# Gated cross-attention with a ternary feed-forward: the load of x is issued two moves earlier in SyncE's queue

### What does this kernel compute?

```python
def reference(x, ctx_768, mask_BxS2_bf1, g_xattn, g_ffn, ...):   # x: 128 x 128 x 256, ctx: 128 x 128 x 192, f32
    def _L0_xattn_ref(x, context, context_mask, Wq, Wk, Wv, Wo):
        q = (x @ Wq).reshape(B, N, HEADS, hd).transpose(0, 2, 1, 3)          # 16 heads of 16
        k = (context @ Wk).reshape(B, M, HEADS, hd).transpose(0, 2, 1, 3)
        v = (context @ Wv).reshape(B, M, HEADS, hd).transpose(0, 2, 1, 3)
        scores = jnp.einsum('bhid,bhjd->bhij', q, k) * scale
        scores = jnp.where(context_mask[:, None, None, :], scores, max_neg)
        attn = jax.nn.softmax(scores, axis=-1)
        out = jnp.einsum('bhij,bhjd->bhid', attn, v)
        return out.transpose(0, 2, 1, 3).reshape(B, N, DIM) @ Wo
    def _L0_ffn_ref(x, W1, b1, W2, b2):
        h = jax.nn.gelu(jnp.einsum('bsd,fd->bsf', x, _ternary(W1)) + b1, approximate=False)
        return jnp.einsum('bsf,df->bsd', h, _ternary(W2)) + b2
    x = x + jnp.tanh(g_xattn[0]) * _L0_xattn_ref(_layernorm(x), ctx_768, ...)
    x = x + jnp.tanh(g_ffn[0]) * _L0_ffn_ref(_layernorm(x), ...)
    return x
```

### What does the change do?

In even groups `sp_group` issues the load of x, with its wait on `ln_ready`, after the moves for batch 1 of the next group and ahead of the move of the maxima of batch 0 of the next group. Before, it was the last thing in the group. It takes place in the even groups with at least six groups left, 29 in all. Nothing else changes.

```diff
@@ sp_group @@
             move_max(sp, g, 1, max_b1)
             if left >= 1:
                 move_qk(sp, g.after(1), 1, split1, scored_before)
+            if g.parity == 0 and left >= 6:
+
+                sp.wait_ge(ln_ready, x_past)
+                load_x(sp, g.half + 3)
             if left >= 1:
                 move_max(sp, g.after(1), 0, max_b0)
             if left >= 2:
                 move_qk(sp, g.after(2), 0, split2, scored_b0)
-            if g.parity == 0 and left >= 6:
-
-                sp.wait_ge(ln_ready, x_past)
-                load_x(sp, g.half + 3)
```

### What does the profiler show before the change?

How to read it: one execution, slowest core, us unless ns; L and a number is a source line. 1 busy time by engine, 2 the same in 40 slices (tenths; PEclk the granted TensorE clock), 3 DMA queues, 4 the chain that set the end, 5 groups by cost and what they waited for, 6 DMA issues and landing times.

```text
span 1503.3 us, 52891 instructions
## 1 busy us (share of the span) xinstructions
PE 1341.9 (89%) x18085; PEld 1000.7 (67%) x18085; DVE 1255.4 (84%) x2998; ACT 969.0 (64%) x1683; POOL 838.0 (56%) x1233
## 2 busy tenths in 40 slices
PE   2789999999999999999999999789999999999998
PEld 1567777777777777777777777556666666666665
DVE  6688888888888888888888888878888888888886
ACT  2577777777777777777777777455555555555553
POOL 7478878878878878888887886511111111111110
PEclk9799999999999999999999999879999999999999
DMA  2644444444444444444444444300101001001011
GB/s 69 104 110 104 106 115 105 101 118 107 98 116 106 102 116 103 103 108 112 103 104 118 105 100 84 94 4 31 40 28 42 28 28 42 28 28 42 28 42 43
DMA packets 155728, 118.99 MB, mean 79 GB/s; under 512 B 22320, under 2 KB 155440, under 8 KB 155696
## 3 DMA queue, kind: packets, MB, share of 16 engines
q1 hardware_dynamic: 137840, 102.30, 27.5%
q10 hardware_dynamic: 17856, 16.26, 4.7%
HBM read 32.53 MB, written 16.78 MB: 33 GB/s over the span
## 4 chain that ended last, share of the span: by engine, by line
PE 46%; DVE 17%; DMA 14%; issue 13%; ACTq 5%; ACT 4%; POOL 1%; DVEq 1%; SPq 0%; POOLq 0%
DMA qk_rows<-smaxT 13%; PE bank L1225 13%; PE bank L1254 6%; PE bank L1255 6%; PE bank L382 6%; DVE smax L904 6%; PE bank L353 5%; ACTq L230 4%; PE bank L310 3%; DVE y L1212 2%; DVE v L895 2%; PE bank L451 2%; DVE attn L936 2%; PE bank L440 2%; ACT hid L1236 2%
## 5 line engine op out<-in xcount | busy, mean ns | idle before, releaser
L1065 POOL TENSOR_TENSOR prob<-prob 128x512 f16<-128x512 f32 x512 | 533.9, 1043 | 161.0 <-ACT prob L657 148.9
L657 ACT ACTIVATE prob<-bank,masks 128x512 f32<-128x512 f32 x512 | 352.2, 688 | 145.8 <-PE bank L420 142.9
L904 DVE TENSOR_REDUCE smax<-bank 128x4 f32<-128x512 f32 x512 | 345.9, 681 | 108.3 <-PE bank L382 108.3
L1319 POOL TENSOR_TENSOR xres<-xres,b2g 128x1024 f32 (+1 forms) x32 | 75.4, 2356 | 430.5 <-ACT yln L1189 413.4
L1236 ACT ACTIVATE hid<-bank,b_sb 128x512 f32<-128x512 f32 x256 | 175.8, 687 | 211.5 <-PE bank L1225 205.1
L1241 DVE TENSOR_TENSOR hidl<-hid 128x512 f16<-128x512 f32 x256 | 225.6, 881 | 80.5 <-ACT hid L1236 79.6
L1225 PE MATMUL bank<-y,w1T 128*128 128x512 f16 x1024 | 264.6, 381 | 28.8 <-DVE y L1212 27.6
L1254 PE MATMUL bank<-w2T,hid 128*128 128x256 f16 x1024 | 237.4, 273 | 0.8 <-ACT w2T L1165 0.8
L1255 PE MATMUL bank<-w2T,hidl 128*128 128x256 f16 x1024 | 237.3, 273 | 0.0
L382 PE MATMUL bank<-qk_rows 64*128 64x128 f16 x2048 | 203.7, 221 | 21.4 <-DMA qk_rows<-smaxT 17.2
L440 PE MATMUL bank<-v,prob 128*128 128x32 f16 x2048 | 213.3, 181 | 3.7 <-POOL prob L1065 2.9
(11 more groups left out here) (116 smaller groups left out, 2594.2 us busy)
## 6 DMA issues: line engine op xcount, KB each, us to landing
qk_rows<-qk SPq DMA_DIRECT2D x260, 128.0 KB, 3.4
xres<-in_x_dram SPq DMA_DIRECT2D x32, 512.0 KB, 4.1
qk_rows<-qk SPq DMA_DIRECT2D x256, 64.0 KB, 2.8
out_dram<-ystage SPq DMA_DIRECT2D x32, 512.0 KB, 2.9
qk_rows<-qk ACTq DMA_DIRECT2D x124, 128.0 KB, 3.6
ctx_sb<-in_ctx_dram SPq DMA_DIRECT2D x64, 192.0 KB, 3.8
qk_rows<-smaxT SPq DMA_DIRECT2D x128, 16.0 KB
w_raw<-in_L_ffn_W_dram SPq DMA_DIRECT2D x2, 1024.0 KB, 6.8
```

What stands on the lines that cost most here:

```text
L657: act.activation(prob[u][:], st_bank[u % 2][:], ACT.Exp, bias=0.0, scale=masks[g.parity][:, 2 + b:3 + b]).then_inc(exp_done, 1)
L904: dve.tensor_reduce(smax[:, b, u * UH:(u + 1) * UH], sm_bank[u % 2][:].rearrange("p (h j) -> p h j", h=UH), AX.X, ALU.max).then_inc(max_ta ...
L1065: pool.tensor_tensor(prob[u][:].bitcast(F16)[:, 0::2], prob[u][:], prob[u][:].bitcast(BF16)[:, 1::2], ALU.subtract).then_inc(prob_split, 1)
```

### What were the times without the change?

| what | before |
|---|---|
| time, median of 3 runs (lowest to highest) | 1505.34 us (1505.0 to 1511.6) |
| time of the profiled execution | 1505.34 us |
| its span in the profile | 1503.3 us |
| TensorE, busy share | 89% |
| VectorE, busy share | 84% |
| ScalarE, busy share | 64% |
| GpSimd, busy share | 56% |
| moved by DMA | 118.99 MB, mean 79 GB/s |
| chain that ended last, largest line | DMA qk_rows<-smaxT, 13% of the span |

### What happened to the run time?

Run time went up by 5.7%.

The changed kernel takes 1593.46 us (1590.68 to 1598.86), the kernel before 1507.14 us in the same comparison: ratio 1.0573, 95% interval 1.0534 to 1.0612. That is 86 us slower, where 9 us were forecast and 23 us called the worst.

The account below looks back on a forecast made before the run. The prediction took a loop through several engines as the bound, its longest step the 3.40 us transfer of the row maxima. 29 x 0.3 = 9 us more, with nothing given back, took 1505 us to 1514 us, between 1503 and 1528 us.

Parts of the forecast that it names:

- The direction and the place: Transfer of the row maxima in even groups of the attention stage: slower 0.56, same 0.40, faster 0.04.
- a small collision in the DMA engines: Load of x meeting moves from ScalarE's queue ahead of the maxima in 29 even groups: 29 x 0.3 = 9 us more.
- SyncE's queue is not held up: SyncE in even groups: free at about 611.8 us, 2 us before the maxima are ready, so the queue delays nothing.
- nothing is given back elsewhere: Old place of the load in even groups: it costs nothing there, so moving it away gives nothing back.
- Wrong step 1: Transfer of the maxima, even groups: of the load's 1.5 us about 0.9 fits beside the moves, 0.3 us (0 to 0.8) added.
- the load's 4.1 us to landing: Load of x in even groups: issued at 611.4 us, it lands 4.1 us later at the earliest, at 615.5 us.
- Wrong step 2: TensorE's wait for the maxima: only the longer transfer counted, 9 us, at worst 23 us; no clock term.

### Why was the prediction wrong?

**The direction and the place were right, the size was not.** It forecast 1514 us from a small collision in the DMA engines. The load of 512 KB of x, issued 2.2 us ahead of the row maxima (16 KB, for which TensorE's next scores wait), made the kernel 86 us slower (1507 to 1593 us, ratio 1.0573). The main cause is that x is in the DMA engines ahead of the maxima and makes their transfer 1.8 us longer; two fifths of the loss are TensorE's clock, which falls in the longer wait.

**Right: SyncE's queue is not held up.** The prediction said that the wait on the norm and the issue of the load would end about 2 us before the maxima are ready. They end 1.8 us before. That nothing is given back elsewhere is borne out too: with the load moved, but kept behind the maxima, the kernel took 0.9981 of the time before (0.9955 to 1.0007).

**Wrong step 1, a term mis-sized: what the load adds to the transfer of the maxima.** The prediction took the DMA engines' busy share of 0.59 beside the load's 1.5 us, let about 0.9 us of it fit into the gaps of ScalarE's moves, a figure that no row gives, and was left with 0.3 us, 0.8 us at most. It also read the load's 4.1 us to landing as the earliest, where the page has it as the median (3.5 us is the shortest). Measured, the transfer went from 3.4 us to a median of 5.2 us in even groups, 1.8 us more, slightly over the whole 1.5 us of the load. The load did not fit into gaps, because x was served first and the moves of ScalarE's queue, which had been issued 0.6 us later, only then:

```profile
qk_rows<-qk ACTq DMA_DIRECT2D x1, 128.0 KB, 5.2
```

That move landed 3.7 us after its issue before and, in this row of the DMA view of the changed kernel, 5.2 us after. The maxima came behind x and among the last packets of those moves. The evidence that it is work ahead in the engines, and neither the order in SyncE's queue nor a load nearby:

- with the load issued from ScalarE's queue, the maxima still took 4.6 us in the median, with x 2.8 us ahead of them, and the kernel 1592 us;
- with half the bytes in the new place, the maxima took 4.1 us in the median and the kernel 1528 us;
- with the load 1.3 us earlier, so 3.5 us ahead, the maxima took 4.5 us and the kernel 1560 us;
- with the load issued right behind the maxima, they took 3.3 us and the kernel the time of before.

One thing stays open. With the changed order and the moves of ScalarE's queue issued behind the copy of the maxima, the maxima still took 4.6 us in the median, though the kernel took 1496 us, with the issue of those moves off ScalarE's way to the copy. So these moves need not be ahead of the maxima for a delay. But x was only 1.6 us ahead in that run and the moves followed the maxima by 0.2 us, so how much of the 1.8 us goes through them in the changed kernel is not shown.

The Trainium skill, page "DMA: Bandwidth & Descriptors", section "Issuing engines are not separate DMA queues", says that DMAs of different issuing engines run on the same 16 DMA engines. The run with the load on ScalarE's queue agrees: 1592 us beside 1593 us. Its section "Queues, rings and completion order" has each DMA engine take turns between queues packet by packet. Where x and the moves of ScalarE's queue met, the trace does not show even turns: 358 packets of SyncE's queue and none of ScalarE's in the microsecond from 608 us, then 78 and 208 in the next. The runs do not tell why.

**Wrong step 2, a mechanism left out: TensorE's clock.** The prediction counted only the longer transfer. But TensorE, 89% busy before, now stood still for about 2 us in even groups, and in ten of the last 27 pairs of an even and an odd group the granted clock then fell from 1.00 (2.4 GHz) to 0.50 (1.2 GHz), within the wait or up to 1.6 us behind it. In seven of the ten it fell twice: the pair with the fall at 513 us had a second one at 527 us, after TensorE had stood still for another 1.5 us. Why the other 17 pairs kept the full clock is not shown. The ten pairs take 32.4 to 34.8 us instead of about 30.4 us. VectorE and ScalarE, which live on TensorE's results, lose that time too. With six matmuls that do nothing useful put into the wait, the transfer stayed at 5.1 us, the clock at 1.00 from 90 to 960 us, and the kernel took 1558 us instead of 1593 us.

The page "TensorE: Matmul & The Clock Gate" of the Trainium skill, section "HAM oscillation — how this bites in real kernels", describes a matmul kernel whose waits for DMA throttle the clock again and again. This trace agrees, with a mean granted clock of 0.959 after and 0.983 before, and 0.981 with the wait filled.

**The sum, with the measured sizes.** A pair of groups took 28.67 us before, 30.31 us with the change and the wait filled, 31.57 us with the change alone, means of the last 27 intervals between loads. So 27 x 1.64 = 44 us come from the longer transfer of the maxima and 27 x 1.26 = 34 us from the clock. The interval before these took 28.93 us before and 35.92 us after (35.34 us with the wait filled), 7 us more, which the runs do not divide between the two. Together 85 us of the 86 us measured. The main cause is that the 512 KB of x are in the DMA engines ahead of the 16 KB for which TensorE waits, and two fifths of the loss are the clock, as its consequence.

**Why the rows could have said it.** The step of 3.4 us is the whole way from the issue of the maxima to TensorE, and TensorE waited for it 60 times in the 64 groups before, up to 0.5 us, so every delay of it was bare. What was in the engines ahead of the maxima was to be added whole, 1.5 us in 29 groups = 44 us, as an estimate, and that sum alone is near what the longer transfer cost. Sharing out the busy share was the error.

### What carries over to other kernels?

Sum the bytes that are issued shortly ahead of a small transfer on the critical path, whatever their queue, and add their whole time: here 1.5 us of load, issued 2.2 us ahead, cost 1.8 us, and half of it 0.7 us. A free issuing queue says nothing about the DMA engines. Issue the bulk load right behind the small transfer, not ahead of it: here that single step in the order is worth 86 us against 0. Where a change lengthens a wait of a busy TensorE, look at the granted clock as well, since the wait may be paid a second time at half the clock.

### What was not expected of the hardware?

A load of 512 KB issued 3.5 us ahead of the maxima still lengthened them by 1.1 us, since it was itself waiting for moves issued before it. And after the load the DMA engines stay at a share above 1.00 for several microseconds while moving only 98 to 159 GB/s, where the load itself ran at 366 GB/s and a share of 1.05; windows of the changed kernel:

```profile
608.00:609.00 1.00, 1.00 (x12) 0.90 (x10) 1.00 (x3) 0.81 (x3) 1.00 (x2) 1.00 1.05 366
...
610.00:611.00 1.00, 1.00 (x21) 0.91 (x17) 1.00 (x3) 0.63 (x2) 0.56 (x2) 1.00 1.04 98
...
612.00:613.00 1.00, 0.00 (x0) 0.00 (x0) 0.00 (x0) 0.00 (x0) 0.00 (x0) 1.00 1.06 159
```

The same moves of q and k ran at a share of 0.56 before, from 616 to 618 us. Why packets that follow a backlog take longer each was not tried. It can be part of why the transfer of the maxima grew by 1.8 us and not by 1.5 us.
